# Joining the last three expert blocks to their tokens by matrix products

## What was changed

The first 20 blocks go the old way. The last three (`JOINED`) are not scattered: POOL gathers the gate weight of each of their rows from a small table in HBM (`row_weights`, which SP writes from the gate weights during the expert part), DVE makes for each of the three blocks a matrix of 128 rows by 1,024 tokens (`select`: the gate weight where the token is the row's, else zero), and PE multiplies it with the block's results into four PSUM banks (`joined0`, `joined1`), 8 products of 128x128x256 for a block. The shares of the first 20 blocks are loaded after block 19 has been stored, and added by DVE between the last blocks (groups 0 and 1 after block 20, groups 2 and 3 after block 22). For groups 0 and 1 PE adds `acc` into PSUM by a product with the identity; for groups 2 and 3 DVE adds PSUM to `acc`. Rows of `expert_shares` that are no longer written are filled with zeros by two DMAs of 1 MB in the first part. The two halves of one bank now hold the results of alternate blocks, and PE waits for the bias add of block b - 1 where it waited for that of b - 2.

```diff
@@ -292,6 +292,7 @@
                     sp.wait_ge(x_stored, 16 + 1)
                     following.load_rows(sp)
                 following.load_pieces(sp, *((2, 4) if i == 0 else (4, len(following.pieces))))
+                shared.fill_shares(sp, i)
             residual(B - 2)
             following.load_last(sp)
             following.store_values(sp, B - 1, staged)
@@ -1256,7 +1257,7 @@
             def dispatch(n):
 
                 pool.wait_ge(router.rows_made, 2 * n + 2)
-                pool.wait_ge(shared.filled_all, 16)
+                pool.wait_ge(shared.filled_all, 16 * shared.FILLS)
                 pool.wait_ge(router.slots_made, TOP * (n + 1))
                 for tt in range(TT):
                     for k in range(TOP):
@@ -1925,7 +1926,7 @@
 
         nc = self.nc
 
-        pool.wait_ge(filled_all, 16)
+        pool.wait_ge(filled_all, 16 * Shared.FILLS)
         nc.gpsimd.iota(self.ends[:], pattern=[[P, self.MOST]], base=P, channel_multiplier=0,
                        allow_small_or_imprecise_dtypes=True).then_inc(self.const_made, 1)
         nc.gpsimd.iota(self.positions[:], pattern=[[1, self.positions.shape[1]]], base=0, channel_multiplier=0,
@@ -1980,6 +1981,7 @@
         self.b1_cols = raw.tensor("b1_cols", [P, HT, NE])
         self.b2_rows = raw.tensor("b2_rows", [P, NE, D])
         self.y_sb = over_heads.tensor("y_sb", [P, self.YB, D])
+        self.over_heads = over_heads
 
         self.low = Region(nc, "e_", shared.start + LOW_OF_CROSS, shared.kept)
         self.xb = self.low.tensor("xb", [P, self.XB, D + PLACE_WORDS])
@@ -2036,7 +2038,11 @@
     YB = weights.YB
     EARLY = router.EARLY
 
-    shares = nc.dram_tensor("expert_shares", (PLACES, D), F32, kind="Internal").ap()
+    shares = shared.shares
+    row_weights = nc.dram_tensor("row_weights", (PLACES, 1), F32, kind="Internal").ap()
+    JOINED = 3
+    SCATTERED = BLOCKS - JOINED
+    SUMMED = 2
 
     with ExitStack() as ctx:
         def sb(name, shape, dt=F32):
@@ -2055,7 +2061,9 @@
         xb = weights.xb
         xbT, hT, y_sb, w1_of_block = weights.xbT, weights.hT, weights.y_sb, weights.w1_of_block
 
-        share = Region(nc, "e_", shared.start + OVER_HEADS, shared.kept).tensor("share", [P, TOP * TT, D])
+        share = weights.over_heads.tensor("share", [P, TOP * TT, D])
+        columns = weights.over_heads.tensor("columns", [P, TOKENS])
+        select = [weights.over_heads.tensor("select0", [P, TOKENS]), weights.spare.tensor("select1", [P, TOKENS])]
         tail = Region(nc, "e_", shared.start + OVER_HEADS + 16 * 1024, shared.start + LOW_OF_CROSS)
         acc = [tail.tensor("acc0", [P, TT // 2, D]), weights.spare.tensor("acc1", [P, TT // 2, D])]
         at = lambda t: acc[t // (TT // 2)][:, t % (TT // 2)]
@@ -2066,9 +2074,16 @@
         rstd = sb("rstd", [P, TT])
         minus_mean = sb("minus_mean", [P, TT])
         shift = sb("shift", [P, TT])
-
-        hps = psum("hps"); yps = psum("yps"); xps = psum("xps", 1); route = psum("route", 1)
-        last_element["bank"] = route[:, 0]
+        place_f = sb("place_f", [P, JOINED, 1]); beyond = sb("beyond", [P, JOINED, 1]); token = sb("token", [P, JOINED, 1])
+        row_weight = sb("row_weight", [P, JOINED])
+
+        hps = psum("hps"); yps = psum("yps", 1); joined0 = psum("joined0", 1); xps = psum("xps", 1); joined1 = psum("joined1", 3)
+        yps = yps[:].rearrange("p a (b d) -> p (a b) d", d=D)
+        last_element["bank"] = joined1[:, 0]
+        joined_bank = lambda g: joined0[:, 0] if g == 0 else joined1[:, g - 1]
+        joined_tile = lambda t: joined_bank(t // GT)[:, t % GT * D:t % GT * D + D]
+        slot_of = SCATTERED % XB
+        assert slot_of + JOINED <= XB
 
         res_loaded = sem("res_loaded")
         xb_loaded, bias_loaded = weights.xb_loaded, weights.bias_loaded
@@ -2077,6 +2092,9 @@
         y_ps = sem("y_ps"); y_made = sem("y_made"); y_stored = [sem(f"y_stored{n}") for n in range(YB)]
         share_loaded = [sem(f"share_loaded{g}") for g in range(GROUPS)]
         sums = sem("sums"); scales_made = sem("scales_made"); tail_chain = sem("tail_chain"); var_made = sem("var_made"); rstd_made = sem("rstd_made")
+        weights_made = sem("weights_made"); table_stored = sem("table_stored"); weights_loaded = sem("weights_loaded")
+        columns_made = sem("columns_made"); row_weight_made = sem("row_weight_made"); token_chain = sem("token_chain")
+        select_made = sem("select_made"); joined = sem("joined"); joined_ps = sem("joined_ps"); whole = sem("whole")
         res_made = sem("res_made"); stored = sem("stored"); dve_gate = shared.dve_gate
 
         xr = x.rearrange("b (t p) d -> p (b t) d", p=P)
@@ -2085,13 +2103,19 @@
         group = lambda g: slice(g * GT, (g + 1) * GT)
 
 
-        used = [len(range(n, BLOCKS, YB)) for n in range(YB)]
+        used = [len(range(n, SCATTERED, YB)) for n in range(YB)]
 
         @block.sync
         def _(sp):
             sp.wait_ge(router.ordered, len(router.parts))
             for h in range(2):
                 sp.dma_start(acc[h][:], xr[:, h * TT // 2:(h + 1) * TT // 2]).then_inc(res_loaded, 16)
+
+            sp.wait_ge(weights_made, 1)
+            with nc.allow_non_contiguous_dma(reason="one weight per row, once"):
+                for k in range(TOP):
+                    sp.dma_start(row_weights[k * TOKENS:(k + 1) * TOKENS, :].rearrange("(t p) a -> p (t a)", p=P),
+                                 router.weight[:, k, :]).then_inc(table_stored, 16)
 
             for n in range(YB):
                 sp.wait_ge(y_stored[n], 16 * used[n])
@@ -2134,9 +2158,26 @@
             scatter(1)
             scatter(2)
             gather(XB)
-            for b in range(3, BLOCKS):
+            def gather_weights():
+
+                nc.gpsimd.memset(row_weight[:], 0.0).then_inc(row_weight_made, 1)
+                pool.wait_ge(row_weight_made, 1)
+                pool.wait_ge(table_stored, 16 * TOP)
+                for j in range(JOINED):
+                    b = SCATTERED + j
+                    pool.wait_ge(xb_loaded[b % XB], 16 * (b // XB + 1))
+                    nc.gpsimd.indirect_dma_start(row_weight[:, j:j + 1], None, row_weights,
+                                                 bass.IndirectOffsetOnAxis(xb[:, b % XB, D:D + 1].bitcast(I32), 0),
+                                                 bounds_check=PLACES - 1, oob_is_err=False).then_inc(weights_loaded, 16)
+
+            for b in range(3, SCATTERED):
                 scatter(b)
                 gather(b + XB - 2)
+                if b == XB:
+                    nc.gpsimd.iota(columns[:], pattern=[[1, TOKENS]], base=0, channel_multiplier=0,
+                                   allow_small_or_imprecise_dtypes=True).then_inc(columns_made, 1)
+                if b == SCATTERED - JOINED:
+                    gather_weights()
             for g in range(GROUPS):
                 pool.wait_ge(var_made, g + 1)
                 nc.gpsimd.tensor_tensor(rstd[:, group(g)], var[:, group(g)], neg_half[:, group(g)], ALU.pow).then_inc(scales_made, 1)
@@ -2176,12 +2217,12 @@
             def results(b, e):
 
                 pe.wait_ge(h_made, b + 1)
-                if b >= 2:
-                    pe.wait_ge(y_made, b - 1)
+                if b >= 1:
+                    pe.wait_ge(y_made, b)
                 if b == 0:
                     for n in range(2, 4):
                         pe.wait_ge(weights.loaded[n], 16 * weights.together)
-                to = yps[:, b % 2, 0:D]
+                to = yps[:, b % 2]
                 for k in range(HT):
                     mm = multiply(nc, to, hT[:, b % 2, k, :], of_expert(W2, e, k), k == 0, k == HT - 1)
                 mm.then_inc(y_ps, 1)
@@ -2194,6 +2235,24 @@
                     pe.wait_ge(router.ordered, router.parts.index(b) + 1)
                 expert.append(pe.value_load(router.expert_of[0:1, b:b + 1], min_val=0, max_val=NE - 1))
                 block_rows(b)
+
+            def join(j, summed=False):
+
+                b = SCATTERED + j
+                pe.wait_ge(y_made, b + 1)
+                pe.wait_ge(select_made, j + 1)
+                for t in range(TT):
+                    mm = multiply(nc, joined_tile(t), select[j % 2][:, t * P:t * P + P], y_sb[:, b % YB], j == 0, True)
+                    if j == JOINED - 1 and t % GT == GT - 1:
+                        mm.then_inc(joined_ps, 1)
+                if j < JOINED - 1:
+                    mm.then_inc(joined, 1)
+
+            def add_own(g):
+
+                pe.wait_ge(sums, (g + 1) * TOP * GT)
+                for t in range(TT)[group(g)]:
+                    multiply(nc, joined_tile(t), ident[:], at(t), False, True)
 
             def run(first, last):
                 for b in range(first, last + 1):
@@ -2203,6 +2262,8 @@
                         fetch(b + 2)
                     if b + 1 < BLOCKS and b + 1 != EARLY:
                         hidden(b + 1)
+                    if SCATTERED < b - 1:
```

(80 more changed lines are left out.)

## What the kernel has to compute

```python
probs = jax.nn.softmax(xf @ gate_w + gate_b, axis=-1)
gates, expert_idx = jax.lax.top_k(probs, 2)
h = relu(einsum('nc,ech->neh', xf, w1) + b1)
expert_out = einsum('neh,ehc->nec', h, w2) + b2          # C = 256, H = 512, E = 8
out = sum over the two chosen experts of gate * expert_out
x = layernorm(x + out)                                    # the output
```

## Baseline

| what | value |
|---|---|
| median of 3 executions | 462.79 us (461.33 to 466.03) |
| the profiled execution's own time | 459.76 us |
| its span (slowest core, core 1) | 458.0 us |
| spans of the eight cores | 453.4, 458.0, 453.5, 454.9, 449.7, 445.9, 446.8, 445.3 us |
| busy share PE / DVE / ACT / POOL | 84% / 65% / 46% / 35% |
| granted PE clock, last four of 40 slices | 0.9, 0.9, 0.5, 0.5 |
| chain that ended last: PE, DVE, DMA | 53%, 21%, 4% |
| DMA moved | 45.07 MB, 34,926 packets, mean 98 GB/s |

### Profiler output for the unedited kernel

How to read it: one execution, slowest core, us unless ns; L and a number is a source line. 1 busy time by engine, 2 the same in 40 slices (tenths; PEclk the granted TensorE clock), 3 DMA queues, 4 the chain that set the end, 5 groups by cost and what they waited for, 6 DMA issues and landing times.

```text
span 458.0 us, 9576 instructions; the slowest of 8 cores (445.3 to 458.0 us)
## 1 busy us (share of the span) xinstructions
PE 383.0 (84%) x3356; PEld 310.5 (68%) x3356; DVE 297.5 (65%) x794; ACT 209.0 (46%) x587; POOL 161.7 (35%) x271
## 2 busy tenths in 40 slices
PE   5798979898989999999999999868598398999700
PEld 4475656666876788688877877546487397999600
DVE  0999796977477864877968796984474054332154
ACT  3433443444469864766566665630132223343103
POOL 4100201010026433333563245635427436653302
PEclk9999999998999999999999999999699799999955
DMA  6992152523004702030211029494202202521062
GB/s 139 275 300 108 50 164 92 163 92 93 1 2 110 173 13 93 0 93 3 93 47 48 1 91 293 124 245 150 58 24 84 73 16 76 159 69 45 2 183 92
DMA packets 34926, 45.07 MB, mean 98 GB/s; under 512 B 7389, under 2 KB 29152, under 8 KB 33984
## 3 DMA queue, kind: packets, MB, share of 16 engines
q1 hardware_dynamic: 31904, 37.09, 28.0%
q0 software_dynamic: 2976, 7.38, 5.1%
HBM read 30.79 MB, written 14.58 MB: 99 GB/s over the span
## 4 chain that ended last, share of the span: by engine, by line
PE 53%; DVE 21%; issue 7%; ACT 6%; DMA 4%; POOL 3%; another core or an unknown queue 3%; DVEq 1%; ACTq 0%; POOLq 0%; SPq 0%
PE g_ps L68 8%; PE e_yps L68 6%; PE e_hps L68 6%; PE c_score L1356 4%; PE c_ring L1370 4%; PE c_ring L61 4%; PE c_ring L1386 3%; PE c_ring L63 3%; PE c_ring L62 3%; PE g_grp L446 3%; DVE c_top L1593 2%; ACT g_diagonal L618 2%; DVE c_PT L1588 1%; DVE e_acc L2337 1%
## 5 line engine op out<-in xcount | busy, mean ns | idle before, releaser
L1273 POOL TENSOR_SCALAR c_E<-c_E,c_recip 128x256 f32<-128x256 f32 x128 | 60.3, 490 | 78.7 <-DVE c_recip L1599 78.7
L1529 ACT ACTIVATE c_E<-c_score,c_bias 128x256 f32<-128x256 f32 x128 | 58.9, 482 | 2.6 <-DVE c_bias L1595 2.6
L68 PE MATMUL e_yps<-e_w,e_hT 128*128 x184 | 45.2, 391 | 7.0 <-ACT e_hT L2247 7.0
L68 PE MATMUL e_hps<-e_xbT,e_w_of_block 128*128 128x128 f32 x368 | 47.0, 283 | 1.9 <-DVE e_w_of_block L2292 1.9
L2247 ACT ACTIVATE e_hT<-e_hps,e_b_cols 128x128 f32<-128x128 f32 x92 | 26.2, 367 | 47.2 <-PE e_hps L68 32.1
L68 PEld LDWEIGHTS e_hps<-e_xbT,e_w_of_block 128*128 128x128 f32 x368 | 44.9, 198 | 2.7 <-issue 2.5
L68 PEld LDWEIGHTS e_yps<-e_w,e_hT 128*128 128x128 f32 x184 | 34.3, 196 | 11.2 <-issue 7.2
L1593 DVE TENSOR_REDUCE c_top<-c_score 128x4 f32<-128x1024 f32 x32 | 39.0, 1218 | 4.0 <-PE c_score L1356 3.9
L1370 PE MATMUL c_ring<-s_ident,c_E 128*128 128x128 f32 x256 | 36.2, 279 | 6.3 <-POOL c_E L1273 3.4
L1370 PEld LDWEIGHTS c_ring<-s_ident,c_E 128*128 128x128 f32 x256 | 27.8, 142 | 15.5 <-issue 8.7
L2112 POOL DMA_INDIRECT expert_shares<-e_y_sb,e_xb x23 | 25.8, 1120 | 33.4 <-DVE e_y_sb L2303 29.7
(11 more groups left out here) (264 smaller groups left out, 977.5 us busy)
## 6 DMA issues: line engine op xcount, KB each, us to landing
e_w<-in_L_ffn_w_dram SPq DMA_DIRECT2D x16, 512.0 KB, 8.1
cross_values<-g_staged SPq DMA_DIRECT2D x3, 1024.0 KB, 4.0
dispatched_rows<-s_unfilled SPq DMA_DIRECT2D x1, 3036.0 KB, 19.6
c_V<-cross_values SPq DMA_DIRECT2D x2, 1024.0 KB, 6.4
e_share<-expert_shares SPq DMA_DIRECT2D x8, 256.0 KB, 5.2
g_x_in<-in_x_dram SPq DMA_DIRECT2D x4, 256.0 KB, 8.1
g_contexts<-in_ctx_dram SPq DMA_DIRECT2D x4, 256.0 KB, 9.4
c_w_values<-in_L_xattn_w_kv_dram SPq DMA_DIRECT2D x2, 512.0 KB, 10.0
```

The costliest lines, as they stand in the source:

```text
L68: return nc.tensor.matmul(out, w, m, start=first, stop=last, skip_group_check=True)
L1273: ins = nc.gpsimd.tensor_scalar(e, e, recip[:, p % 4, j, tt:tt + 1], 1.0, ALU.mult, ALU.mult)
L1529: ins = nc.scalar.activation(E[:, p % 4, j, tt, :], score[:, 2 * (p % 2) + j, tt, :], ACT.Exp, bias=bias[:, p % 4, j, tt:tt + 1], scale=SCALE,
```

## A guess before measuring

It took PE to bound the last blocks and DVE the tail: shares near 432.5, PE from 436.4 to 444.5, 7 us more to an unmoved last variance at 451.5; with 1.5 us allowed for side costs, 464.3 us, range 460.0 to 469.0.

## Measured

Slower: a run takes 4.3% more time than it did.

| | before | after |
|---|---|---|
| median | 462.06 us (458.20 to 466.03, 4 executions) | 489.18 us (478.93 to 517.75, 4 executions) |
| ratio to before | | 1.043 (95% interval 1.027 to 1.059) |
| profiled execution's own time | 459.76 us | 487.31 us |
| its span | 458.0 us (core 1) | 485.4 us (core 5) |
| spans of cores 0 to 7 | in the table above | 463.1, 467.7, 470.4, 455.8, 476.6, 485.4, 472.2, 480.9 us |

A forecast was written before the change was run, and what follows sets the result against it.

The forecast's parts named there:

- four things at 1.5 us together: Whole kernel: PE clock drop, building 1,024-column matrices on DVE, 2 MB of fills and the word table, allowed 1.5 us together.
- the fall of PE's clock: Tail: PE's clock may fall in its idle 3 us, adding about 3 us in the first products after it.
- The sum: Tail: shares near 432.5, PE work from 436.4 to 444.5, then 7 us of statistics and additions; last variance unmoved at 451.5.
- the freed wait: Tail: three blocks leave the path of last scatter (2.12 us) and share loads (4.62 us more); DVE was idle 8.19 us.
- the terms of the prediction: Tail: two group additions at 1.67 us each, bias add 0.5, then PE's 1.8 + 3.6 + 1.8 + 0.9 us.
- 11 us of new products: Tail: PE's added products, said to take back what the loads' wait gave, 11 us.

## Review

### Why the prediction was wrong

The prediction said 464.3 us and no measurable change; the kernel is 4.3% slower (1.027 to 1.059), some 20 us.

**Main cause: the store of the gate weight table.** SP writes 2,048 single words of 4 bytes, packed into 8 KB of HBM, while the expert blocks run. The indirect gathers and scatters of the blocks' rows crawl beside it: one gather on core 0 landed 20.87 us after its issue, one on core 5 22.57 us after, PE stood still for lack of rows, and from the bias add of block 11 to that of block 17 it took 37.8 us in the mean of the eight cores instead of 22.4. Added by itself to the kernel before, that store cost 15.5 us of the 20: 474.93 and 475.02 us where the kernel before took 459.45, and 35.0 us for those blocks. Stored as 128 runs of 64 bytes, with the rest of the change kept, it cost nothing that shows: 22.4 us for those blocks, ratio 1.006 (0.999 to 1.012).

**The step that failed.** The prediction put four things at 1.5 us together: the fall of PE's clock, the building of the selection matrices, "2 MB of fills, and a table of 2,048 single words". It gave no reason for the table's part and counted no wait of PE for rows in the blocks; the table measured 15.4 us there (37.8 less 22.4). PE lives from a row gather every 3.73 us in that stretch. The sum had also put the clock alone at about 3 us, so that the 1.5 was short even without the table. No cost of the fills shows: the bias add of block 0 starts at 340.1 us in the mean of the cores, at 339.5 before.

**What the words do.** Their number is not the price: with 1,024 words those blocks took 11.1 us more, with 2,048 12.6 us, and with 2,048 words each in its own 64 bytes nothing more. Nor is it the source: with the store alone, laid out so that neighbouring words come from one partition, the kernel took 4.0% more (3.0 to 5.1). The trace's packet records show whom it hits. A word takes 7 to 9 ns at the median in the changed kernel. What is held are the gathers' and scatters' packets of 4 KB, four rows each: between the bias adds of blocks 11 and 17 their mean was 202 to 236 ns on the eight cores before, and 651 to 987 ns after. Over 1 us took four of them on one core and two on another before, and 63 to 94 on each core after. With the words 64 bytes apart it was 5 to 19 on each core at a mean of 224 to 318 ns, and with the runs of 64 bytes none at 204 to 223 ns. So packed single-word writes hold up other traffic, and spaced ones do so a little, without PE having to wait. Not told apart: whether it is the sharing of 64 bytes, or that 8 KB lies in a smaller piece of the memory than the 128 KB of the spaced table.

By the Trainium skill, "DMA: Bandwidth & Descriptors", section "Specifications", transfers under 512 bytes make the DMA engine read, modify and write. No run here shows that reading, and size alone did not decide: the spaced words are as small, and those blocks took no longer beside them.

**The packets of the store.** In the 32 us around it on core 0 the hardware queue holds 2,399 packets for 0.32 MB, where the kernel before has 1,056 packets for 1.05 MB in the same 32 us of its span. By the Trainium skill, "DMA: Bandwidth & Descriptors", section "Rules for kernel authors", a strided last dimension lowers to one descriptor per element and should be made contiguous. The trace agrees, with 2,048 words among the 2,399 packets.

**The tail was sized well.** The prediction said that the freed wait is given back: the shares arrive while DVE holds block 21's bias add behind them, PE idles, and new products follow, so that the last variance lies where it lay. With the table stored as runs, block 19's bias add to the end took 35.8 us in the mean of the cores, 34.8 before. In that kernel core 0 took 17.3 us from block 20's bias add to the first statistics, where the terms of the prediction make 17.9. (Its "11 us of new products" is loose: at its own rate the 28 products are 12.6 us. The sum does not use the 11.) The fall of PE's clock, put at 3 us, cost less on core 0 of the changed kernel: 2.96 us instead of 1.89 for block 22's results and 4.38 instead of 3.62 for the next join, 1.8 us. That DVE's wait for the shares is what gives the gain away is not shown: with the sums moved behind the bias adds the ratio went from 1.006 to 0.998, and the two intervals overlap.

**Two waits it did not see.** PE now needs the bias add of block b - 1 before block b's results: the first two bias adds come 2.81 us apart where they came 1.38 apart (core 0), though from block 0 to 4 the cores' means are 15.1 and 14.8 us. And DVE waits for the gathered weights in front of the selection matrix. That is 0.2 us in the changed kernel, but 0.8 to 3.7 us with the table stored as runs, where those gathers land 3.4 to 5.9 us after their issue on three cores and not 2.2. Why they are slower there is open. From block 17's to block 20's bias add that kernel takes 12.6 us in the mean, the changed kernel and the one before 11.2.

**What is not the change's.** Between blocks 4 and 5 some cores lose up to 10 us to something that the trace cannot name. It hits cores 0 to 3 before (7.5 to 14.7 us between bias adds, 5.7 to 5.9 on cores 4 to 7) and cores 4 to 7 after (9.8 to 16.0). The slowest core has it in both.

### What to carry to other kernels

Price a DMA also by how its bytes are cut up and by where the pieces land, not by its bytes alone: 8 KB written as packed single words held row gathers up for 20 us, and written as 64-byte runs it cost nothing that shows. Keep small tables in the layout that the SBUF tile has and move the index arithmetic to the reader; here three operations on 128x3 did it, and the wait for the gathered weights that came with it (up to 3.7 us) is the thing to look at next. And where a wait is taken off the end, look at which engine waits in its place and what stands in that engine's order behind it, then count the new work: here a wait of DVE for the shares and three joins of 3.6 us each stand where the wait for the last scatter and load stood, and the tail is no shorter.

### What the runs showed of the hardware

- 2,048 writes of 4 bytes cost 12.6 us of the expert blocks when packed into 8 KB, 11.1 us when there are 1,024, nothing when they lie 64 bytes apart (the store then lands in 5.9 us, not 24.6).
- The cost falls on other packets: the words take 7 to 9 ns each at the median, while the 4 KB packets of the gathers and scatters went from 202 to 236 ns to 651 to 987 ns in the mean.
- It seems to reach across cores. With the words from one partition, core 3's gather took 19.08 us though it was issued 7.8 us ahead of the core's own store, and 15 of its packets took over 1 us (up to 6.6) and had ended by then. With half the words, core 1's gather and its 512 KB loads (20.72 and 16.0 us) were issued over 6 us ahead of its own store. In the changed kernel itself 8 to 11 packets of cores 2, 5 and 7 that take over 1 us start ahead of the core's own store. In the kernel before and with the runs of 64 bytes no core has more than 6 such packets in all. Which of the other cores' writes hold them is not shown.
